# The same products of an expert stage in another order, with two more buffers, and four gathers moved up

**Trace summary.** One profiled execution on the slowest core, in us unless ns is written; L12 is line 12 of the kernel. 1 busy time (PEld: TensorE's weight loads), 2 busy tenths in 40 slices (PEclk: granted clock), 3 DMA queues, 4 the chain that ended last, 5 costly groups with the idle time before them and its releaser, 6 DMA issues.

```text
span 427.8 us, 7663 instructions
## 1 busy us (share of the span) xinstructions
PE 378.0 (88%) x2129; PEld 290.8 (68%) x2129; DVE 282.6 (66%) x926; ACT 152.9 (36%) x309; POOL 243.3 (57%) x281
## 2 busy tenths in 40 slices
PE   0997867999999999999999999998789999999920
PEld 0896645677677776777777676775568788888810
DVE  4689992368778887884544543433446878877875
ACT  2658652323133231323323232441152533543220
POOL 4442406775555656556565567313777777777771
PEclk9997999999999999999999999999598999999995
DMA  7652002488888887888878778843534334434442
GB/s 269 231 168 66 2 1 76 136 241 282 262 270 247 269 270 254 273 244 280 260 252 273 254 236 255 270 168 102 153 108 123 113 110 123 124 108 117 121 123 62
DMA packets 44666, 78.02 MB, mean 182 GB/s; under 512 B 6784, under 2 KB 33120, under 8 KB 44640
## 3 DMA queue, kind: packets, MB, share of 16 engines
q1 hardware_dynamic: 33184, 47.23, 34.1%
q0 software_dynamic: 10752, 29.37, 23.4%
q10 hardware_dynamic: 704, 1.12, 0.8%
HBM read 56.72 MB, written 20.97 MB: 182 GB/s over the span
## 4 chain that ended last, share of the span: by engine, by line
PE 51%; POOL 24%; issue 13%; DVE 5%; DMA 5%; ACT 0%; POOLq 0%; DVEq 0%; SPq 0%
POOL space_a L505 14%; PE bank L1270 13%; PE bank L1285 12%; PE bank L1290 7%; POOL space_b L505 7%; PE bank L1259 7%; PE bank L1273 7%; PE bank L1157 2%; DMA space_a<-xn_rows,slot_token 2%; POOL space_a L451 1%; PE bank L1148 1%; PE bank L1166 1%; DMA x_all<-in_x_rows 1%; DVE space_b L798 1%; DMA y_rows<-space_a 1%
## 5 line engine op out<-in xcount | busy, mean ns | idle before, releaser
L451 POOL DMA_INDIRECT space_a<-xn_rows,slot_token x128 | 121.4, 948 | 94.9 <-issue 47.7
L646 ACT ACTIVATE space_a<-bank 128x512 f32<-128x512 f32 x64 | 34.7, 595 | 145.0 <-PE bank L1273 145.0
L505 POOL DMA_INDIRECT space_a<-y_rows,y_row x60 | 61.4, 1023 | 18.3 <-issue 18.3
L853 DVE COPY space_a<-bank 128x512 f32<-128x512 f32 x64 | 41.3, 686 | 44.4 <-PE bank L1290 44.4
L846 DVE SCALAR_TENSOR_TENSOR space_a<-space_a,bank 128x512 f32<-128x512 f32 x64 | 41.1, 683 | 34.8 <-ACT space_a L646 34.8
L1270 PE MATMUL bank<-space_a,w_sb 128*128 128x256 f32 x256 | 63.6, 391 | 0.0
L1285 PE MATMUL bank<-w_sb,space_a 128*128 128x256 f32 x256 | 60.7, 380 | 0.3 <-DVE space_a L853 0.3
L1270 PEld LDWEIGHTS bank<-space_a,w_sb 128*128 128x128 f32 x256 | 46.1, 189 | 14.8 <-issue 9.6
L505 POOL DMA_INDIRECT space_b<-y_rows,y_row x36 | 35.6, 988 | 31.0 <-DMA y_rows<-space_a 20.6
L1285 PEld LDWEIGHTS bank<-w_sb,space_a 128*128 128x128 f32 x256 | 46.2, 190 | 5.9 <-issue 0.9
L1178 PE MATMUL bank<-xn_t,up_sb 128*128 128x256 f32 (+1 forms) x192 | 46.9, 396 | 2.6 <-DVE hs L757 2.6
(11 more groups left out here) (145 smaller groups left out, 518.1 us busy)
## 6 DMA issues: line engine op xcount, KB each, us to landing
y_rows<-space_a SPq DMA_DIRECT2D x32, 512.0 KB, 4.2
w_sb<-in_w_t SPq DMA_DIRECT2D x32, 352.0 KB, 4.4
w_sb<-in_w_main SPq DMA_DIRECT2D x32, 256.0 KB
w2r_sb<-in_w_rest SPq DMA_DIRECT2D x64, 48.0 KB
x_all<-in_x_rows SPq DMA_DIRECT2D x4, 512.0 KB, 8.8
xn_rows<-xn_all SPq DMA_DIRECT2D x4, 512.0 KB, 3.1
space_a<-xn_rows,slot_token POOLq DMA_INDIRECT x128, 3.5
out_rows<-space_b SPq DMA_DIRECT2D x16, 128.0 KB, 2.5
```

Of the source, the lines that this page charges most:

```text
L451: pool.indirect_dma_start(xg[c][i][:, h, :], None, xn_rows, bass.IndirectOffsetOnAxis(ap=index(h), axis=0)).then_inc(xg_in[c][i], 16)
L505: pool.indirect_dma_start(ring[b % RING][:, s, k, :], None, y_rows[0:pairs * 2 * SLOTS, :], bass.IndirectOffsetOnAxis(ap=y_row[:, 2 * b + ...
L646: act.activation(th[i][:], bank[2 + i][:], ACT.Tanh, scale=0.5).then_inc(th_ready[i], 1)
L853: dve.tensor_copy(y_sb[c][:, :, i, :], bank[4 + i][:].rearrange("p (s d) -> p s d", s=2)).then_inc(y_ready[i], 1)
```

**Starting point.**

| what | value |
|---|---|
| median of three runs | 430.49 us |
| the profiled execution's own time | 429.5 us |
| its span | 427.8 us |
| PE busy | 378.0 us (88%) |
| PE busy, 140 to 180 us (steady turns) | 40.00 of 40.00 us |
| DVE busy, 140 to 180 us | 32.47 us |
| DMA share, 140 to 180 us | 0.82 |
| PE busy, 360 to 390 us (steady batches) | 30.00 of 30.00 us |
| POOL busy, 360 to 390 us, by 23 gathers | 23.01 us |
| tanh of one expert, L646, mean | 595 ns |
| `z_of`, L615, two halves | 1.12 us |
| copy or hidden of one expert on DVE, L853, L846, mean | 686, 683 ns |
| one gather of token rows, L451, mean | 948 ns |

**Computes.**

```python
xn = layernorm(x)                                     # x: 8 batches x 256 tokens x 256
# attention on xn, with a layer norm of its own inside
z = layernorm(xn) * gamma + beta
q, k, v = z @ Wq, z @ Wk, z @ Wv
s = softmax(causal(q @ k.T / 16)) @ v @ Wo + xn
# mixture of experts on xn: 64 experts, inner width 176, the 6 best of each token
probs = softmax(xn @ gate_w.T)
w, idx = top_k(probs, 6); w = w / sum(w)
h_e = silu(xn @ w1[e].T)                              # w1: 64 x 176 x 256
y_e = h_e @ w2[e].T                                   # w2: 64 x 256 x 176
routed = sum over the 6 experts of w * y_e
g, u = split(xn @ shared_gate_up.T); shared = (silu(g) * u) @ shared_down.T
out = x + s * silu(routed + shared)                   # all in float32
```

**Patch.** Three things change. `up` and `down` are split into a whole-array part and a rest, and a turn's order on TensorE becomes: whole-array `up` of the next pair, transposes, whole-array `down`, column halves of `up`, row halves of `down`. `up` gets a second pair of banks (6 and 7) and the transposed x a second pair of buffers, taken by parity. The parts of batch 0 and of the shared expert that sat in banks 6 and 7 move to banks 0, 1 and 5, and the last turns are reordered round them. On GpSimd, the first four gathers of batch 1 come ahead of the second group of gathers of batch 0, and no longer wait for the last hidden values.

```diff
+        up_bank = [bank[2:4], bank[6:8]]
...
             pool.sem_inc(gathers_begun, 1)
             gather_ks(0, range(0, 2), yg_first, E // 2 - 2)
 
+            for c in range(2):
+                for i in range(2):
+                    pool.wait_ge(xg_t_done[c][i], E // 4)
+            pool.sem_inc(gathers_begun, 1)
+            gather_ks(1, range(0, 2), yg_first, E // 2 - 2)
+
             pool.wait_ge(y_stored[0], 16 * (E // 4))
             pool.sem_inc(gathers_begun, 1)
             gather_ks(0, range(2, 4), yg_first, E // 2 - 1)
 
             for i in range(2):
-                for c in range(2):
-                    pool.wait_ge(xg_t_done[c][i], E // 4)
                 pool.wait_ge(hid_ready[i], E // 2)
-            pool.sem_inc(gathers_begun, 1)
-            gather_ks(1, range(0, 2), yg_first, E // 2 - 2)
-
             pool.wait_ge(y_stored[1], 16 * (E // 4))
             pool.sem_inc(gathers_begun, 1)
             gather_ks(0, range(4, K), yg_rest)
...
                 def two(j):
-                    hidden_tanh(n0 + 2 * j)
-                    copy_x(1, n0 + 2 * j + 1, m0 + j)
-                    hidden_tanh(n0 + 2 * j + 1)
                     copy_x(0, n0 + 2 * j + 2, m0 + j + 1)
+                    hidden_tanh(1, n0 + 2 * j + 1)
+                    copy_x(1, n0 + 2 * j + 3, m0 + j + 1)
+                    hidden_tanh(0, n0 + 2 * j + 2)
 
                 copy_x(0, n0, m0)
-                repeat(act, r, E // 4 - 1, two)
+                hidden_tanh(0, n0)
+                copy_x(1, n0 + 1, m0)
                 if isinstance(r, int):
+                    repeat(act, r, E // 4 - 2, two)
                     act.wait_ge(gb_in, 16)
                     act.wait_ge(shift2_ready, 1)
                     z_of(0)
-                    z_evac(0, bank[6])
+                    z_evac(0, bank[0])
+                    copy_x(0, E // 2 - 2, E // 4 - 1)
+                    hidden_tanh(1, E // 2 - 3)
+                    g_evac(0, bank[0])
+                    copy_x(1, E // 2 - 1, E // 4 - 1)
+                    hidden_tanh(0, E // 2 - 2)
+                    hidden_tanh(1, E // 2 - 1)
+                    vo_evac(0, bank[1])
                     z_of(1)
...
-            def up(c, n, m):
+            def up_main(c, n, m):
 
                 pe.wait_ge(w1_in[c], 16 * (m + 1))
                 for i in range(2):
                     pe.wait_ge(xg_t_ready[i], n + 1)
-                    pe.wait_ge(hid_ready[i], n)
+                    if not isinstance(n, int) or n > 1:
+                        pe.wait_ge(hid_ready[i], n - 1)
                     for k in range(HC):
-                        pe.matmul(bank[2 + i][:, 0:SLOTS], w1_sb[c][:, i, k, 0:P], xg_t[i][:, k, :], start=k == 0, stop=k == HC - 1)
+                        pe.matmul(up_bank[c][i][:, 0:SLOTS], w1_sb[c][:, i, k, 0:P], xg_t[c][i][:, k, :],
+                                  start=k == 0, stop=k == HC - 1)
+
+            def up_rest(c):
+
                 for k in range(HC):
                     for i in range(2):
-                        ins = pe.matmul(bank[2 + i][64 * i:64 * i + IR, SLOTS:2 * SLOTS], w1_sb[c][:, i, k, P:I],
-                                        xg_t[i][:, k, :], start=k == 0, stop=k == HC - 1, skip_group_check=True)
+                        ins = pe.matmul(up_bank[c][i][64 * i:64 * i + IR, SLOTS:2 * SLOTS], w1_sb[c][:, i, k, P:I],
+                                        xg_t[c][i][:, k, :], start=k == 0, stop=k == HC - 1, skip_group_check=True)
                         if k == HC - 1:
                             ins.then_inc(up_done[i], 1)
...
+                def step(c, n, m):
+
+                    up_main(1 - c, n + 1, m + c)
+                    transpose_x(c, n + 2, m + 1)
+                    down_main(c, n, m)
+                    up_rest(1 - c)
+                    down_rest(c)
...
-                def two(j):
-                    n, m = n0 + 2 * j, m0 + j
-                    up(1, n + 1, m)
-                    transpose_x(0, n + 2, m + 1)
-                    down(0, n, m)
-                    up(0, n + 2, m + 1)
-                    transpose_x(1, n + 3, m + 1)
-                    down(1, n + 1, m)
-
-                if isinstance(r, int):
                     repeat(pe, r, last - 1, two)
-                    up(1, E // 2 - 3, last - 1)
-                    transpose_x(0, E // 2 - 2, last)
-                    down(0, E // 2 - 4, last - 1)
-                    transpose_z(0, bank[6])
-                    down(1, E // 2 - 3, last - 1)
-                    up(0, E // 2 - 2, last)
-                    transpose_x(1, E // 2 - 1, last)
-                    g_of(0, bank[7])
-                    up(1, E // 2 - 1, last)
-                    down(0, E // 2 - 2, last)
-                    vo_of(0, bank[6])
-                    down(1, E // 2 - 1, last)
+                    transpose_z(0, bank[0])
+                    up_main(1, end - 3, last - 1)
+                    pe.wait_ge(zt_ready, 1)
+                    transpose_x(0, end - 2, last)
+                    down_main(0, end - 4, last - 1)
+                    up_rest(1)
+                    down_rest(0)
+                    pe.wait_ge(xg_t_ready[0], end - 1)
+                    g_of(0, bank[0])
+                    down_main(1, end - 3, last - 1)
+                    down_rest(1)
+                    up_main(0, end - 2, last)
+                    pe.wait_ge(gt_ready, 1)
+                    transpose_x(1, end - 1, last)
+                    up_rest(0)
+                    up_main(1, end - 1, last)
+                    down_main(0, end - 2, last)
+                    up_rest(1)
+                    down_rest(0)
+                    vo_of(0, bank[1])
```

More of the change, by code:

```diff
@@ L190, in gated_moe_attention @@
         th = [room(0, 2 * SLOTS) for _ in range(2)]
-        xg_t = [room(0, HC * SLOTS).rearrange("p (c s) -> p c s", c=HC) for _ in range(2)]
+        xg_t = [[room(0, HC * SLOTS).rearrange("p (c s) -> p c s", c=HC) for _ in range(2)]]
         hid = [[room(0, 2 * SLOTS) for _ in range(2)]]
@@ L207, in gated_moe_attention @@
         vo = sb("vo", [2, H])
+        xg_t.append([space_b[:, used[1] + i * HC * SLOTS:used[1] + (i + 1) * HC * SLOTS].rearrange("p (c s) -> p c s", c=HC)
+                     for i in range(2)])
         scores = room(1, 3 * P)
@@ L638, in copy_x, with hidden_tanh @@
                     act.wait_ge(xg_t_done[c][i], m + 1)
-                    act.wait_ge(up_done[i], n)
-                    act.copy(xg_t[i][:].rearrange("p c s -> p (c s)"), bank[i][:]).then_inc(xg_t_ready[i], 1)
-            def hidden_tanh(n):
+                    if not isinstance(n, int) or n > 1:
+                        act.wait_ge(up_done[i], n - 1)
+                    act.copy(xg_t[c][i][:].rearrange("p c s -> p (c s)"), bank[i][:]).then_inc(xg_t_ready[i], 1)
+            def hidden_tanh(c, n):
                 for i in range(2):
@@ L645, in hidden_tanh @@
                     act.wait_ge(hid_ready[i], n)
-                    act.activation(th[i][:], bank[2 + i][:], ACT.Tanh, scale=0.5).then_inc(th_ready[i], 1)
+                    act.activation(th[i][:], up_bank[c][i][:], ACT.Tanh, scale=0.5).then_inc(th_ready[i], 1)
             def experts(r):
@@ L662, in experts @@
                     z_of(0)
-                    z_evac(0, bank[6])
-                    z_of(1)
-                hidden_tanh(n0 + E // 2 - 2)
-                copy_x(1, n0 + E // 2 - 1, m0 + E // 4 - 1)
-                if isinstance(r, int):
[L668 to L671, removed]
+                    z_evac(0, bank[0])
[6 more added lines that the diff above has]
+                    vo_evac(0, bank[1])
+                    z_of(1)
+                else:
+                    repeat(act, r, E // 4 - 1, two)
+                    hidden_tanh(1, n0 + E // 2 - 1)
             def again(r):
@@ L845, in hidden @@
                         dve.wait_ge(y_done[i], n - 1)
-                    dve.scalar_tensor_tensor(out=hid[c][i][:], in0=th[i][:], scalar=1.0, in1=bank[2 + i][:],
+                    dve.scalar_tensor_tensor(out=hid[c][i][:], in0=th[i][:], scalar=1.0, in1=up_bank[c][i][:],
                                              op0=ALU.add, op1=ALU.mult).then_inc(hid_ready[i], 1)
@@ L912, in experts @@
                     dve.wait_ge(down_done, 2)
-                    dve.tensor_scalar(extra[:, NT - 2:NT, :].rearrange("p s d -> p (s d)"), bank[6][:], 0.5, None, ALU.mult).then_inc(down_read, 1)
+                    dve.tensor_scalar(extra[:, NT - 2:NT, :].rearrange("p s d -> p (s d)"), bank[5][:], 0.5, None, ALU.mult).then_inc(down_read, 1)
                 def four(t, finishing=()):
@@ L1237, in g_of @@
                 pe.wait_ge(gt_ready, b)
+                if b == 1:
+                    pe.wait_ge(vo_ready, 1)
                 for m in range(HC):
@@ L1267, in up, with down_main @@
                     pe.wait_ge(xg_t_ready[i], n + 1)
-                    pe.wait_ge(hid_ready[i], n)
```

(63 more changed lines are left out.)

**Predicted.** The prediction took TensorE to bound the expert turns and GpSimd to set the end behind them, with TensorE full in the batches too. It summed 4.5 - 1.3 + 3.5 = 6.7 us, so 423.8 us, range 420 to 428.3.

**Effect.** New time over old: 0.9908, so faster.

The changed kernel takes 426.17 us (median of 15 runs, 421.82 to 428.56), the kernel before 429.60 us in the same measurement (15 runs, 428.55 to 431.00). The ratio is 0.9908, with a 95% interval of 0.9885 to 0.9930: faster by 0.9%. It leaves out the run of 428.56 us, which fell in the slower state of the chip; the two medians alone give 0.9920, inside the interval. PE is busy 370.4 us (87%), VectorE 280.8 us (66%).

A forecast was written before the change was run, and what follows sets the result against it.

The forecast's parts named there:

- shorter turns: Expert turns on TensorE: one array-use change less per turn saves about 0.16 us in each of 28 steady turns, 4.5 us.
- wait for z: Start of batch 0: ScalarE makes z behind the tanh of turn 28, so TensorE stalls about 1.3 us.
- The gathers' price: Batches: four gathers move into GpSimd's wait, but TensorE is full, so only VectorE's waits for rows are gained, 3.5 us.
- The turns should end some 3 us earlier: End of the expert turns on TensorE: shorter turns less the stall for z bring it forward some 3 us.
- The way to be slower: Routing turns: VectorE can't keep 6.6 us, the first 16 take 0.3 us more each, gathers' gain lost: 432.9 us; slower 0.05.

**Why the prediction was right, and which of its terms was not.**

The forecast was 423.8 us, 6.7 us less than before, in three terms: 4.5 us from shorter turns, 1.3 us back for a wait for z, and 3.5 us from gathers of y moved into GpSimd's idle time. The measured gain is 0.92% (interval 0.70% to 1.15%), 4.0 us of 429.6 (3.4 us between the medians, 429.60 and 426.17). Faster was right, and so was the range. The sum was too large because its largest term did not reach the end; and the term that did come out, the gathers', did so for another reason than the forecast gave.

- **The main cause is the four moved gathers.** From the last stores on, GpSimd gathers rows of y one behind the other until the last batch, 0.30 us apart. In the traces of the kernel before, of the change and of all six experiments, the last gather ends 8.59 to 8.68 us before the span does, while the spans run from 418.8 to 429.2 us. Four gathers of 1.25 us taken out of that chain, into a wait of 6.38 us, are what the change gained: with them alone the kernel took 424.85 us, ratio 0.9906, and the whole change has 0.9908. From the first gather behind the store to the end of the last, the chain took 120.91 us before and 116.50 us with them alone.
- **The gathers' price was near, but its reason did not hold.** The forecast gave this term 3.5 us; it measured 4.0 us (0.94% of 429.0). The forecast held that TensorE, full in the batches, would hold the end back, so that the gathers could give only what VectorE waits for rows: 2.09 and 0.5 us in the last batch and about 1 us in the first ones. With the moved gathers alone VectorE still waited 2.13 and 0.45 us in the last batch, and 1.21 us in the first ones (0.46 and 0.98 before), and TensorE's last product ended 4.1 us earlier (408.67 against 412.75 us) though its turns had ended only 0.97 us earlier (296.43 against 297.40 us). In the change itself the first of these waits fell to 0.42 us, for the same gain. So the gain did not come out of VectorE's waits, and TensorE was no limit to it: all of them follow GpSimd's chain. That 3.5 is near 4.0 is luck.
- **Shorter turns: right in mechanism and size, for the turns.** The forecast said that a change in the way products use the array costs TensorE 0.15 to 0.19 us, and that the new order has one less, 4.5 us over 28 turns. The turn went from 6.74 to 6.59 us, all of it in the transposes (1.02 to 0.87 us), 3.9 us over the 26 steady turns ahead of the one that transposes the rows of turn 28. By the begin of that turn the five traces in the new order are on average 3.9 us ahead of the three in the old one (251.8 against 255.7 us).
- **"The turns should end some 3 us earlier": the step that failed.** They ended 2.2 us earlier in the profiled execution of the change, and with the order alone in place 0.06 us earlier (297.34 against 297.40 us). With the order alone the kernel took 430.65 us, ratio 1.0027. The forecast had no term for the token rows of turn 28 (of 0 to 31). TensorE waited for them 0.74 us before, 2.80 us in the change and 3.08 us with the order alone. The 2.06 us between the first two can be read off the traces, to 0.1 us: the transposes now come at once behind `up`, so TensorE asks for its rows 1.1 us earlier in the turn, without the column halves ahead of them (2.93 us behind the turn's begin before, 1.83 us after); and GpSimd, held for 7.4 us by four steps of the second layer norm and the wait for VectorE's statistics ahead of them, issues the gathers of the second expert's rows 1.06 us later in the turn (the first at 251.96 against a turn that begins at 251.60 us; before, 255.44 against 256.14). The statistics came 3.48 us earlier (the first step at 243.18 against 246.66 us) where the turn came 4.54 us earlier.
- **Taking that wait away gave the order's gain back.** With the four norm steps moved behind the gathers of turn 28, the changed kernel took 420.64 us, ratio 0.9803. The same move in the old order gave 0.9889, against 0.9906 without it. So the order is worth 0.86% of the time before (0.9889 against 0.9803), 3.7 us, where no wait stands in the way, and nothing as it was made (0.9906 against 0.9908).
- **The wait costs more than its own 2.80 us.** The later steps brought the changed kernel 1.05% between the ratios, 4.5 us, and 4.5 us between the two traces' spans (423.3 and 418.8 us). By those traces the turn's second half starts 3.38 us earlier (254.16 against 257.54 us): 2.80 us of wait, 0.14 us by which the turn began earlier, and 0.44 us since the transposes, cut in two by the wait, no longer overlap. Another 0.66 us is won at the stores (the first gather behind them comes 4.04 us earlier), and 0.5 us by faster gathers behind it (117.10 us from that first one to the end of the last in the change, 116.57 us without the wait).
- **The clock can add to it.** With the order alone, the trace shows TensorE's granted clock at 0.58 and 0.56 for the 4 us behind the wait, and 1.64 us lost. The changed kernel's trace shows full clock there. Its runs spread over 6.2 us (421.82 to 428.06, without the one of 428.56), the 15 of the kernel before over 2.5 us, the four of the changed kernel without the wait over 0.85 us. That some of its executions lose this and others don't would fit: the seven of them above 426 us have a mean granted clock of 0.957 over the whole kernel, the seven below 0.962. But in the ten runs with the order alone time and clock do not go together (430.5 us on average at 0.963 or more, 430.3 us below), 1.64 us is only a part of 6.2, and only one execution of each kernel was traced: what spreads the runs of the change is open.
- **The wait for z: right.** Forecast 1.3 us, measured 1.08 us. With z made earlier the wait was gone and the kernel took 424.29 us, ratio 0.9891 (0.9852 to 0.9930), which by its time can't be told from the change; in its trace 1.18 us more were won between turn 28 and the last gather.
- **A term left out behind the turns.** Of the 2.24 us that the turns ended earlier, GpSimd's first gather behind the store got 0.61 us. VectorE copied turn 30's result only behind the last hidden values, at 291.24 us, 0.80 us after the products were done, where it had been 0.04 us; and GpSimd's first gather behind the store came 5.0 us after the store's issue (292.60 us), where it had been 4.1 us (294.08 us). The moved gathers run in that time, and the traces without them have 4.14 to 4.16 us in either order; with them it is 4.36 and 4.38 us in the old order and 5.01 us in the change. So they lengthen it; why more so in the change is open. The copy belongs to the new order: with the order alone the turns ended as before, the store went out 0.70 us later, and the first gather behind it came 0.71 us later, half of the 1.44 us by which that kernel's last gather was later. The other half is in slower gathers, which is open.
- **The way to be slower: it didn't happen.** The forecast gave 432.9 us if VectorE could not keep a turn of 6.6 us and 16 turns took 0.3 us more each; those terms are 4.8 us, not the 2.4 us that 432.9 is above 430.49, and the difference is not worked out. VectorE kept up. It was busy 33.35 us of the 40 from 140 to 180 us, and TensorE 40.00. The loss that did come, 0.3% with the order alone, arose from turn 28 on.

**What to carry to other kernels.**

A saving in a stage's steady turns counts only if the irregular turns let it through (here 3.9 us of it shrank to 0.06 us with the order alone): look for the one turn where a second engine does something else between its regular jobs, and ask whether the new order wants its product earlier than the old one did. When two stages are bound by different engines, find the chain that sets the end (here the gap from the last gather to the end, the same within 0.1 us in eight traces) and cost the change on that chain. And if a change has two independent parts, expect their values to depend on where the waits are: here the gathers alone gave 0.9%, the order alone cost 0.3%, and moving four small steps of another engine made those 0.3% a gain of 0.8%.

**What the runs showed of the hardware beyond that.**

- Row halves straight behind column halves cost no more than behind whole-array products: 1.06 us for eight in both orders. Column halves took 1.00 us behind either whole-array part.
- A wait of 3.1 us in two pieces (0.78 and 2.30 us) in an otherwise full TensorE was followed by half clock in one trace, and one of 2.80 us (0.79 and 2.01 us) and one of 2.82 us (1.01 and 1.81 us) in two others were not.
- As the batches begin, with TensorE idle in part, the clock falls in all eight traces. The windows of the kernel after show it, in the third column from the end:

```profile
296.00:298.00 2.00, 0.00 (x0) 0.00 (x0) 0.48 (x1) 0.00 (x0) 0.83 (x2) 0.74 0.66 203
298.00:300.00 2.00, 1.86 (x6) 1.69 (x7) 0.00 (x0) 0.00 (x0) 1.51 (x2) 0.50 0.80 279
...
310.00:312.00 2.00, 2.00 (x9) 1.71 (x8) 0.00 (x0) 0.95 (x2) 1.70 (x2) 0.84 0.42 123
```

It is at its lower level from about 297 to 310.6 us here, and was from 299.9 to 310 us before; with the gathers alone it was low for some 3 us only, from about 304 us. The gap from the last gather to the end is the same in all three (8.59, 8.67 and 8.63 us): TensorE at half speed for 13.6 us or for 3.4 us made little difference where GpSimd sets the pace: from the first gather behind the store to the end of the last it was 117.10 us in the change and 116.50 us with the gathers alone.
